# An 8-core transformer kernel: norms from PSUM, constants built on GpSimd, the token shift in the copies, and a new order of the engines' work

## The diff under test

- The identity, shift and corner matrices are built on GpSimd by memset and affine_select, and their three loads go. The filling of the rotary tables moves from VectorE to GpSimd.
- TensorE starts its dummy products, five instead of four and of zeros instead of ones, after the first two presets; one more follows the first transpose.
- The first norm only subtracts the mean before the transpose. Its scale goes into the copy of v, and q and k, which are normalized anyway, take it as a factor in their lower bounds.
- The other norms read and write their input in PSUM. For the feed-forward norm ScalarE copies the early half of the features into bank B, and one VectorE instruction norms both banks; after the first attention ScalarE copies the residual sum from PSUM to SBUF. The last norm ends in one instruction instead of two.
- For the projections of a layer TensorE makes one plain transpose of h. ScalarE copies its early half, and VectorE its late half into columns one token further on, so that the projection reads the shifted row. Column 0 is preset to zero.
- All orders in TURNS are new.

```diff
+FIRST_LOADS, ROTARY_LOADS, LAYER_LOADS, FFN_LOADS = 2, 6, 1 + DEPTH, 5 + 4 * DEPTH
-WARM_UPS = 4
+WARM_UPS, MORE_WARM_UPS = 5, 1
...
-        xTs = per_sample_layer("xTs", [P, TOK])
+        xTs = per_sample_layer("xTs", [P, TOK + 1])
...
-            load_x(0)
-            load_x(1)
-            load(ident[:, :], ident_c, s_id)
-            for i in range(2, STREAMS):
+            for i in range(STREAMS):
                 load_x(i)
...
-            load(shift[:, :], shift_c, s_lr)
-            load(corner[:, :], corner_c, s_lr)
...
         @block.gpsimd
         def _(pool):
             pool.memset(halfpow[:, :], -0.5).then_inc(s_init, 1)
-            pool.memset(ones[:, :], 1.0).then_inc(s_init, 1)
+            pool.memset(zeros[:, :], 0.0).then_inc(s_init, 1)
+            pool.wait_ge(s_init, 2)
+            for step, (tile, ahead) in enumerate(((ident, 0), (shift, 1), (corner, 1 - P))):
+                pool.memset(tile[:, :], 0.0).then_inc(s_const, 1)
+                pool.wait_ge(s_const, 2 * step + 1)
+                pool.affine_select(tile[:, :], tile[:, :], [[-1, P]], ALU.not_equal, 1.0, base=ahead,
+                                   channel_multiplier=1).then_inc(s_const, 1)
             for i in range(STREAMS):
-                pool.memset(ss1[i][:, 0:HEADS, 1], (1e-12 / SIM_SCALE) ** 2).then_inc(s_init, 1)
-                pool.memset(ss1[i][:, HEADS:HEADS + 1, 1], 1e-24).then_inc(s_init, 1)
                 pool.memset(ss[i][:, :, 1], 1e-24).then_inc(s_init, 1)
...
             for s in range(SAMPLES):
+                for l in range(DEPTH):
+                    pool.memset(xTs[s][l][:, 0:1], 0.0).then_inc(s_init, 1)
...
+            def fill_rotary_tables():
+                pool.wait_ge(s_lr, 16 * ROTARY_LOADS)
+                for l in range(DEPTH):
+                    for part in range(2):
+                        qs = qks[:, l, part, :].unsqueeze(1).broadcast_to([P, TILES, DH])
+                        pool.tensor_tensor(tab[l][:, :, part, 0, :], rot[:, :, part, 0, :], qs, ALU.mult)
+
+                        for a in range(2):
+                            this, other = (slice(DH // 2 * x, DH // 2 * (x + 1)) for x in (a, 1 - a))
+                            ins = pool.tensor_tensor(tab[l][:, :, part, 1, this], rot[:, :, part, 1, this],
+                                                    qs[:, :, other], ALU.mult)
+                ins.then_inc(s_wd, 1)
...
                     for n in range(3):
                         yield
                         norm_rstd(n)
+                        if n == 0 and i == 0:
+                            yield
+                            fill_rotary_tables()
...
-                    act.activation(v1[s][:, t, 0:DH], A[:, P + DH:P + 2 * DH], copy).then_inc(kv_sb[i], 1)
+                    act.wait_ge(rstd_ready[i], 1)
+                    act.activation(v1[s][:, t, 0:DH], A[:, P + DH:P + 2 * DH], affine,
+                                   scale=rstd[i][:, 0:1]).then_inc(kv_sb[i], 1)
...
+                    yield
+                    act.wait_ge(h_ready[i], 1)
+                    act.activation(x1[i][:, :], B[:, 0:P], copy).then_inc(xT_sb[i], 1)
...
-                    act.activation(xTs[s][l][:, cols(t)], A[:, 0:P], copy).then_inc(xT_sb[i], 1)
+                    act.activation(xTs[s][l][half(0), cols(t)], A[half(0), 0:P], copy).then_inc(xT_sb[i], 1)
...
                     yield
+                    act.wait_ge(h_ready[i], entering(l) + 1)
+                    act.activation(B[:, 0:64], hm[i][l][:, 0:64], copy).then_inc(xT_sb[i], 1)
+                    yield
                     act.wait_ge(xT_ps[i], 4 + 3 * l)
...
         @block.vector
         def _(dve):
-            dve.wait_ge(s_init, PRESETS)
             links = [0] * STREAMS
-
-            def fill_rotary_tables():
-                dve.wait_ge(s_lr, 16 * ROTARY_LOADS)
...
+                def centred(at):
+                    dve.tensor_scalar(at, at, mv[i][:, 0:1], None, ALU.subtract).then_inc(own[i], 1)
+                    links[i] += 1
+
+                def scaled_onto(dst, src, base):
+                    dve.wait_ge(own[i], links[i])
+                    return dve.scalar_tensor_tensor(out=dst, in0=src, scalar=rstd[i][:, 0:1], in1=base,
+                                                    op0=ALU.mult, op1=ALU.add)
+
...
                 def attention_block():
                     yield
                     dve.wait_ge(s_ld[i], 16)
                     stats(xin[i][:, :])
+                    dve.tensor_scalar(y[i][:, :], xin[i][:, :], mv[i][:, 0:1], None, ALU.subtract).then_inc(y_ready[i], 1)
                     variance(1.0 + EPS, EPS * EPS)
                     yield
-                    dve.wait_ge(rstd_ready[i], 1)
-                    normed(y[i][:, :], xin[i][:, :]).then_inc(y_ready[i], 1)
+                    dve.wait_ge(s_init, PRESETS)
+                    dve.wait_ge(var_ready[i], 1)
+                    dve.tensor_scalar(ss1[i][:, 0:HEADS, 1], arg[i][:, :].broadcast_to([P, HEADS]), (1e-12 / SIM_SCALE) ** 2,
+                                      None, ALU.mult).then_inc(own[i], 1)
+                    dve.tensor_scalar(ss1[i][:, HEADS:HEADS + 1, 1], arg[i][:, :], 1e-24, None, ALU.mult).then_inc(own[i], 1)
+                    links[i] += 2
...
                     pr = B[:, 0:P]
                     stats(pr)
+                    scaled = A[:, 0:P]
                     link(dve.tensor_scalar(arg[i][:, :], mv[i][:, 1:2], EPS, EPS, ALU.add, ALU.mult),
-                         dve.scalar_tensor_tensor(out=y[i][:, :], in0=pr, scalar=mv[i][:, 0:1],
+                         dve.scalar_tensor_tensor(out=scaled, in0=pr, scalar=mv[i][:, 0:1],
                                                   in1=outg[:, :], op0=ALU.subtract, op1=ALU.mult))
-                    stats(y[i][:, :])
+                    stats(scaled)
                     dve.tensor_tensor(arg[i][:, :], arg[i][:, :], mv[i][:, 1:2], ALU.add).then_inc(var_ready[i], 1)
+                    centred(scaled)
                     yield
                     dve.wait_ge(rstd_ready[i], 2)
-                    link(normed(y[i][:, :], y[i][:, :]))
-                    dve.tensor_tensor(x1[i][:, :], xin[i][:, :], y[i][:, :], ALU.add).then_inc(x1_ready[i], 1)
+                    scaled_onto(pr, scaled, xin[i][:, :]).then_inc(x1_ready[i], 1)
                     dve.wait_ge(x1_ready[i], 1)
-                    stats(x1[i][:, :])
+                    stats(pr)
                     variance()
                     yield
                     dve.wait_ge(rstd_ready[i], 3)
-                    normed(h[i][0][:, :], x1[i][:, :]).then_inc(h_ready[i], 1)
+                    normed(h[i][0][:, 0:DIM], pr).then_inc(h_ready[i], 1)
...
-                    if l == 0 and i == 0:
-                        yield
-                        fill_rotary_tables()
+                    yield
+                    dve.wait_ge(xT_ps[i], 2 + 3 * l)
+                    dve.tensor_copy(xTs[s][l][half(1), 1 + t * P:1 + (t + 1) * P], A[half(1), 0:P]).then_inc(late_sb[i], 1)
...
                 def layer_ffn(l):
                     yield
-                    dve.wait_ge(h_ready[i], 2 + 2 * l)
+                    dve.wait_ge(xT_sb[i], early_at(l))
                     dve.wait_ge(xT_ps[i], 3 + 3 * l)
-                    late = A[:, 0:64]
-                    stats(hm[i][l][:, 0:64], late)
+                    stats(B[:, 0:64], A[:, 0:64])
                     variance()
                     yield
                     dve.wait_ge(rstd_ready[i], 4 + l)
-                    normed(y[i][:, 0:64], hm[i][l][:, 0:64])
-                    normed(y[i][:, 64:128], late).then_inc(y_ready[i], 1)
+                    dve.tensor_scalar(y[i][:, :].rearrange("p (b d) -> p b d", b=2)[:, ::-1, :], ps[i][:, :, 0:64],
+                                      mv[i][:, 0:1], rstd[i][:, 0:1], ALU.subtract, ALU.mult).then_inc(y_ready[i], 1)
...
                     whole = B[:, NCH * P:(NCH + 1) * P]
                     stats(whole)
                     variance()
+                    centred(whole)
                     yield
                     dve.wait_ge(rstd_ready[i], 4 + DEPTH)
-                    link(normed(y[i][:, :], whole))
-                    dve.tensor_tensor(x1[i][:, :], x1[i][:, :], y[i][:, :], ALU.add).then_inc(x1_ready[i], 1)
+                    scaled_onto(y[i][:, :], whole, x1[i][:, 0:DIM]).then_inc(x1_ready[i], 1)
...
+            pe.wait_ge(s_init, 2)
+
+            def dummy_products(count):
+                for _ in range(count):
+                    pe.matmul(ps[0][0:P // 4, 1, 0:2 * P].rearrange("p (a n) -> p a n", n=P // 4), zeros[:, :],
+                              zeros[:, :].unsqueeze(1).broadcast_to([P, 8, P // 4]), start=True, stop=True)
+
+            dummy_products(WARM_UPS)
             pe.wait_ge(s_init, PRESETS)
-
-            for _ in range(WARM_UPS):
```

(84 more changed lines are left out.)

28 lines of the change are left out of this document (14 added, 14 removed).

## The program it belongs to

```python
DIM, DEPTH, HEADS, DIM_HEAD, WINDOW, INNER, HID = 128, 2, 8, 64, 64, 512, 341

def attention(x):                       # x: (16, 256, 128); layer_norm(x) * norm_g first
    q, k, v = xn @ Wq, xn @ Wkv[:, :64], xn @ Wkv[:, 64:]
    q, k = l2norm(q * 16) * 4, l2norm(k) * 4            # one k and v for the 8 heads
    out = softmax(q k^T) v                              # all 256 keys
    return layer_norm(out @ Wout, out_norm_g)

def shift_token(t):
    t1, t2 = jnp.split(t, 2, axis=-1)
    t2 = jnp.pad(t2, ((0, 0), (1, 0), (0, 0)))[:, :-1]   # second half of the features, one token later
    return jnp.concatenate([t1, t2], axis=-1)

def _layer(x, wqkv, qs, ksc, wo, lg, lb, w1, b1, w2, b2):
    h = shift_token(x)
    q, k, v = jnp.split(h @ wqkv, 3, axis=-1)           # 8 heads of 64
    q, k = l2norm(q) * qs, l2norm(k) * ksc
    q, k = rotary_xpos(q, k)
    x = x + local_attention(q, k, v) @ wo               # windows of 64, looking one window back
    h = layer_norm(shift_token(x)) * lg + lb
    a, g = jnp.split(h @ w1 + b1, 2, axis=-1)
    return x + (a * gelu(g)) @ w2 + b2

x = x + _layernorm(attention(_layernorm(x)))
x = x + _layernorm(_layer(_layer(_layernorm(x), ...), ...))
```

## The kernel as it stood

| | us |
|---|---|
| median of 3 runs | 146.26 (145.82 to 147.32) |
| profiled execution, device time | 145.7 |
| its span on the slowest core (all cores 140.6 to 143.1) | 143.0 |
| TensorE matmul busy | 127.3 (89%) |
| VectorE busy | 100.1 (70%) |
| ScalarE busy | 100.4 (70%) |
| GpSimd busy | 67.6 (47%) |

### Its profile

The page is one execution under the profiler, slowest core; times in us unless marked ns, Lnnn a source line. Parts: engine busy times, 40 slices in busy tenths (PEclk is TensorE's granted clock), DMA queues, the critical chain, the costliest instruction groups (busy, mean ns, idle before and its releaser), DMA issues.

```text
span 143.0 us, 3584 instructions; the slowest of 8 cores (140.6 to 143.1 us)
## 1 busy us (share of the span) xinstructions
PE 127.3 (89%) x1336; PEld 91.2 (64%) x1336; DVE 100.1 (70%) x304; ACT 100.4 (70%) x317; POOL 67.6 (47%) x96
## 2 busy tenths in 40 slices
PE   4998789998999898699789999989999899999980
PEld 1354529856476565377678855857657477998970
DVE  1556525479998999978853889688399667137894
ACT  3136792457473579798599998856999999965620
POOL 4330000031285777699742068473479996513122
PEclk9999999999999999999999999999999999999997
DMA  2739994000000020000300000000000041000011
GB/s 85 201 96 295 299 281 82 9 0 7 0 5 0 0 63 15 0 0 7 73 0 7 0 2 0 0 5 0 0 0 5 0 108 45 0 5 0 2 37 37
DMA packets 8482, 6.33 MB, mean 44 GB/s; under 512 B 3173, under 2 KB 7185, under 8 KB 8465
## 3 DMA queue, kind: packets, MB, share of 16 engines
q1 hardware_dynamic: 8033, 5.78, 14.8%
q10 hardware_dynamic: 432, 0.33, 0.7%
HBM read 4.79 MB, written 0.26 MB: 35 GB/s over the span
## 4 chain that ended last, share of the span: by engine, by line
PE 60%; DVE 20%; ACT 9%; issue 3%; DMA 3%; POOL 2%; SPq 1%; POOLq 0%; ACTq 0%; DVEq 0%
PE ps L757 11%; PE ps L704 6%; PE ps L853 6%; PE ps L743 6%; PE ps L699 5%; PE ps L811 5%; PE ps L827 4%; DVE y L547 4%; PE ps L715 4%; PE ps L864 3%; DVE st L538 3%; DMA ident<-in_ident_dram 3%; PE ps L803 2%; ACT p L434 2%; DVE mv L539 2%
## 5 line engine op out<-in xcount | busy, mean ns | idle before, releaser
L335 POOL TENSOR_TENSOR rstd<-arg,halfpow 128x1 f32<-128x1 f32 x24 | 13.2, 552 | 57.8 <-DVE arg L542 34.7
L757 PE MATMUL ps<-wqkv_s,xTs 128*128 128x512 f32 x48 | 23.6, 604 | 0.0
L478 ACT ACTIVATE ta<-ps,nmax 128x128 f32<-128x128 f32 x64 | 22.8, 376 | 0.8 <-DVE nmax L634 0.7
L346 POOL TENSOR_TENSOR ta<-ta,tb 128x512 f32<-128x512 f32 x16 | 20.4, 1274 | 4.6 <-DVE tb L615 4.4
L356 POOL TENSOR_TENSOR ta<-ta,rn 128x512 f32<-128x512 f32 x16 | 16.7, 1043 | 6.3 <-ACT rn L407 5.1
L362 POOL TENSOR_TENSOR ta<-ta,rsm 128x512 f32<-128x512 f32 x16 | 16.7, 1046 | 3.5 <-DVE rsm L639 3.3
L478 ACT ACTIVATION_READ_ACCUMULATOR ta<-ps,nmax 128x1 f32 x64 | 13.8, 216 | 0.0
L455 ACT ACTIVATE tc<-ps 128x512 f32<-128x512 f32 x16 | 9.6, 600 | 5.0 <-PE ps L757 4.8
L853 PE MATMUL ps<-xT,w_s 128*128 128x128 f32 (+1 forms) x96 | 12.4, 278 | 0.2 <-ACT xT L494 0.2
L699 PE MATMUL ps<-ident,ta 128*128 128x128 f32 x84 | 12.3, 275 | 0.0
L634 DVE TENSOR_REDUCE nmax<-ps 128x4 f32<-128x512 f32 x16 | 10.8, 681 | 1.7 <-PE ps L803 1.6
(11 more groups left out here) (99 smaller groups left out, 276.6 us busy)
## 6 DMA issues: line engine op xcount, KB each, us to landing
wqkv_s<-in_L_ffn_wqkv_dram SPq DMA_DIRECT2D x2, 768.0 KB, 9.1
vm<-v SPq DMA_DIRECT2D x8, 128.0 KB, 2.4
w_s<-in_L_ffn_w_dram SPq DMA_DIRECT2D x1, 682.0 KB
wo_s<-in_L_ffn_wo_dram SPq DMA_DIRECT2D x1, 512.0 KB, 12.5
xin<-in_L_attn_x_dram SPq DMA_DIRECT2D x4, 64.0 KB, 3.6
wq_s<-in_L_attn_Wq_dram ACTq DMA_DIRECT2D x1, 256.0 KB, 3.3
wout_s<-in_L_attn_Wout_dram SPq DMA_DIRECT2D x1, 256.0 KB, 4.4
rot<-in_rot_dram SPq DMA_DIRECT2D x1, 256.0 KB, 5.9
```

The source lines that it names most:

```text
L335: pool.tensor_tensor(rstd[i][:, :], arg[i][:, :], halfpow[:, :], ALU.pow).then_inc(rstd_ready[i], 1)
L346: pool.tensor_tensor(t1[i][:, this], t1[i][:, this], t2[i][:, this], ALU.add).then_inc(qk_rot[i], 1)
L478: ins = act.activation(pb[i][:, e, c, :], bank[:, cols(c)], ACT.Exp, bias=nmax[i][:, e, c:c + 1], accum_out=psm[i][:, e, c:c + 1])
L757: pe.matmul(bank, xTs[s][l][:, cols(t)], wqkv_s[l][:, columns[part]], start=True, stop=True).then_inc(qkv_ps[i], 1)
```

## A guess before measuring

It took a chain of short steps per tile to bound the kernel up to about 20 us, then TensorE, and a chain again in the last norms. 1.5 + 2 + 1 - 1 + 0.3 = 3.8 us less: 142.4 us, range 139.0 to 146.0.

## Measured

The edit saved 4.5% of the run time.

| | before | after |
|---|---|---|
| median, us | 146.25 (145.60 to 147.32, 6 runs) | 139.81 (138.81 to 140.19, 6 runs) |
| ratio | | 0.9545 (0.9497 to 0.9592) |
| profiled execution, device time | 145.7 | 139.84 |
| its span on the slowest core | 143.1 | 138.0 |

A forecast was written before the change was run, and what follows sets the result against it.

The forecast's parts named there:

- Head: Start of the kernel: transpose about 1 us earlier, up to 0.85 us from TensorE's faster pace; counted as 1.5 us less.
- the 1.71 us of the chain: Head: projections of the first two tiles take 1.71 us, the same two instructions later 0.86; up to 0.85 us gained.
- Token shift: Middle: one plain transpose replaces shift products of 3.5 us busy, identity half and corner term; net about 2 us less.
- On an engine that is full: Middle: TensorE, matmuls for 18.57 of 20 us, is full, so the net of about 2 us counts.
- Norms: Middle: feed-forward norm's 736 ns SBUF piece, eight times, saves about 0.5 us each where TensorE waits; counted 1 us.
- ScalarE's copies: Middle: some 12 new copies, about 3 us in all, on ScalarE busy 19.53 of 20 us; counted 1 us lost.
- Tail, the last norm: End of the kernel: the last norm ends in one instruction instead of two, 0.3 us less.
- The new order as a danger: Whole kernel: 12 copies cost 3 us, fixed-order waits as much, about 148 us; slower by over 1% had 0.07.

## Looking back

### Why the prediction was right in its direction, and which terms of its sum were off

The prediction was 142.4 us, 3.8 less, in a range of 139.0 to 146.0; measured were 139.81 us, 6.4 less. The direction and the range held, and the size was too small. That the sum came as near as it did is in part luck: it had 1.4 us too much in the start, 2.6 too little in the middle, and 0.8 outside the span that it did not have at all.

The main cause of the gain is the stretch from the first score product to the last feed-forward product, 4.6 us shorter on every core (122.24 to 117.65 us on core 0). The old code in the new order has a stretch of 122.9 us, so in that order the new code is worth 5.3 us. Two parts of it make these, each put back alone. With all later norms read from SBUF again the stretch was 3.2 us longer, and 3.0 of them come from the norm behind the first attention alone, whose instructions with two tensors in SBUF then ran up to 1.15 us beside GpSimd instead of 0.29; with the token shift made by TensorE again it was 2.1 us longer. Together that is 5.3 us, so nothing is left in it for the other parts. The new order by itself cost the old code 0.7 us there (122.2 to 122.9).

- **Head, forecast 1.5 us less: missed.** The idea was that centring alone lets the first transposes start earlier and that a longer row of dummies keeps TensorE at its faster pace. The first did happen: the centred tile begins 0.54 us behind the start of its statistics, and the normed tile began 1.41 us behind. But the mean time to the first score product went from 15.20 to 15.61 us, and three other kernels with the same head had 15.0, 15.2 and 15.3. The step that failed is that the shorter chain of the tile would stay the chain: the new order puts the second tile ahead of the first on ScalarE, so both wait for the second tile's x. In the timeline of the slowest core of the kernel after, the first tile's transpose has been done since 5.41 us, and ScalarE copies both at 7.24:

```profile
5.08 0.33 PE L750 MATMUL ps<-ident,y 128*128 128x128 f32 x1
...
5.93 0.29 DVE L568 BATCH_NORM_STATS2 st<-xin 128x6 f32<-128x128 f32 x1 [1.41 <-DMA xin<-in_L_attn_x_dram]
...
7.24 0.62 ACT L449 ACTIVATE xT<-ps,ng 128x128 f32<-128x128 f32 x2 [3.81 <-PE ps L750]
...
8.30 1.92 PE L768 MATMUL ps<-wq_s,xT 128*128 128x512 f32 x2
```

  The same code in the orders of before reached the first score product at 14.2 us, 1.0 before the old kernel; the new order gives back 1.4. Over the cores at the full pace alone the three means are 14.7 (old kernel), 14.2 and 15.3 us, so centring, the dummies and the matrices on GpSimd gave about 0.5 us there. That run changed the orders of all engines, so that it is ScalarE's is read from the timeline. The pace was not secured either: two cores of eight ran these projections at 1.91 or 1.92 us for a pair in the profiled executions of both kernels, the others at 1.02, and the slowest core is one of them each time. The prediction took the 1.71 us of the chain for the projections of two tiles, but they are the two products of one tile; the second tile's pair took 1.02 us on that core. On the slowest core of the kernel after the granted clock falls from 1.00 to 0.54 from 8 to 10 us, about the lower level of 1.2 GHz, after TensorE had been busy 0.42 of 2 us (busy time of TensorE's matmuls, its weight loads, VectorE, ScalarE and GpSimd, then the granted clock, DMA share and GB/s):

```profile
6.00:8.00 2.00, 0.42 (x2) 0.23 (x2) 1.73 (x10) 0.62 (x2) 0.55 (x1) 1.00 0.93 135
8.00:10.00 2.00, 2.00 (x4) 0.87 (x5) 0.37 (x4) 0.43 (x2) 0.55 (x1) 0.54 0.75 108
```

  The Trainium skill, "TensorE: Matmul & The Clock Gate", section "What's actually happening", has the engine throttled to half its clock unless recent activity releases it; by that rule the trace agrees here, with 1.92 us against 1.02 for the same pair. On the slowest core of the kernel before the granted clock reads 1.00 where the pair took 1.91 us, so there the duration alone shows the pace.
  What did help is where the matrices are made: with them loaded by DMA again, the mean head of cores 0 to 3 was 17.0 us instead of 15.8. TensorE then waited for the identity, which landed at 5.61 to 6.13 us, its first projection of 512 columns began 0.8 us later in the mean, and six of all eight cores ran projections at half pace, against three of 32 in four kernels that build the matrices on GpSimd.

- **Token shift, forecast 2 us: right in size, by two errors that cancel.** The forecast had a net of about 2 us of TensorE work and all of it paid. Putting the shift back on TensorE added 3.5 us of work, of which 1.5 filled waits and 2.1 were paid. "On an engine that is full" was only nearly so: it had 6.5 us of idle time in 117.6.

- **Norms, forecast 1 us from the feed-forward norms: wrong in place and in size.** With all three kinds back in SBUF, the stretch grew by 3.2 us; with only the four instances of the norm behind the first attention, by 3.0. So the eight feed-forward norms, whose piece from SBUF had a mean of 736 ns, are worth about 0.2 us in the new order: there none of them that read two tensors from SBUF begins beside a GpSimd instruction, and they take 254 to 286 ns. The order alone did that, as they take 275 ns with the old code in the new order too, and it did not shorten the stretch (122.9 us). The costly ones are in two of those four, between 42 and 57 us, where GpSimd is busy most of the time; the other two find it idle. There an instruction with two tensors in SBUF that begins beside a GpSimd tensor_tensor ends just behind it: 1.15, 0.79 and 1.01 us instead of 0.29 and 0.34, and in all 2.1 us more for the norm. With its input in PSUM the step of 0.79 us takes 0.34, though it too begins inside a GpSimd instruction. The rest of the 3.0 us is not separated; one instruction less behind the wait for rstd can be part of it.
  The Trainium skill, "GPSIMD Engine Reference", section "Specifications", says that GpSimd's SBUF interfaces are shared with VectorE and names instructions with two SBUF inputs as contending. The timelines agree (1.15 us, ended 0.16 us behind GpSimd's); both slow forms have two SBUF tensors, x and y, or x and the broadcast rstd. An instruction that reads one tensor from SBUF is not held up (0.68 us inside a GpSimd instruction, in a group of 655 to 679 ns), so a norm with only one of its operands in SBUF could have done as well; that was not run.

- **ScalarE's copies, forecast 1 us lost: not seen.** They are there, 2.2 us for the eight early halves and 1.1 for the four sums, and ScalarE was busy 19.91 of 20 us. But its order now loads tables 4 times instead of 6, at 1.28 us each. With the eight early copies taken out as well as the four sums, the kernel took 3.3 us more, so the copies cost less than what they buy; their own cost was not separated. Fewer table loads are no gain in themselves: the old code in the new order had 4 as well, and its stretch took 122.9 us.

- **Tail, the last norm, forecast 0.3 us: right.** From the last feed-forward product to the end the kernel took 4.03 us and then 3.74, and with the old last norm again 4.03.

- **The new order as a danger: half right.** The fear was a fixed order that makes waits, up to 148 us. It did not happen, as code and order came together. Apart they are worse than the feared 148 us: the old code in the new order took 152.75 us (its start takes 22.3 us in the mean, with a wait of 3.5 us for the first tile), and the new code in the old order 154.9 (16.2 us of idle time instead of 6.5).

- **Not in the prediction:** the time outside the span fell from 2.6 to 1.8 us in the profiled executions. In the other runs of before it is 1.75 to 3.0 us, in those of after always 1.8. The old code keeps it high in the new order too (1.9 to 2.9), and the three matrices' loads do not make it. What does stays open.

### What to carry to other kernels

Look for VectorE instructions with two tensors in SBUF whose mean is far above their shortest, and ask where in time the long ones stand: one norm, of which two instances of four met a busy GpSimd, was worth 3.0 us, and the feed-forward norm, with the longest instructions of this kind in the profile before, almost nothing once the order was new. Moving one operand to PSUM freed them at the price of a ScalarE copy. To see what the parts of such a change are worth, take the old code in the new order as the base and compare one stretch of the span: from there they add up here (3.2 and 2.1 of 5.3 us). A fixed order of the engines belongs to the code that it was made for: each of the two with the other's order was 4.6 to 5.5% slower than the kernel before, so neither part of such a pair can be judged alone, and a shorter chain in the head is worth nothing until the order lets it through.

### What the runs showed of the hardware

- An instruction of 0.29 us on VectorE takes up to 1.15 us beside a GpSimd tensor_tensor of 1.04 us, when both of its tensors are in SBUF; it ends 0.16 us after GpSimd's. With one of the two in PSUM such an instruction keeps its time (0.34 us at 45.18 in the kernel after, inside a GpSimd instruction of 1.27 us), and so does one that reads a single tensor from SBUF (0.68 us at 46.64).
- Half pace of TensorE in the head is a matter of single cores: the same program gave heads of 15.0 and 16.65 us on two cores of one execution. In the kernels before and after, a core at the full pace takes 7.4 us from its first projection of 512 columns to its first score product, and one at half pace 8.3 to 9.3. The slowest core sets the time: in the profiled execution of the kernel after it took 138.0 us, and the slowest core at the full pace 137.1.
- The same pair of 512-column products takes 1.02 us on a core at the full pace and 1.9 us on one at half pace. The granted clock shows this on the slowest core of after (0.54 from 8 to 10 us), but reads 1.00 on the slowest core of before, where the pair took 1.91 us.
